# The V product of an attention kernel cut into two column halves, and a reordered start

## The diff under test

The V product of the preceding step is no longer made in one piece at the end of a step. It is made in two halves of 256 queries, one behind each of the step's two max units with their scores; for the first key tile of a half it is still one piece of 512, behind the first unit. At the start, the three W matrices are turned behind the eighth max unit instead of ahead of the first, into a bank of the ring, and ScalarE copies them after its work on the second sequence. The first max rows are turned before unit 18 instead of unit 20, and SyncE sends them ahead of the load of the second stack and of the stores of the second sequence's parts, where they had been behind these.

```diff
@@ -52,6 +52,7 @@
     HS2 = NT // 2
     HALF = T // 2
     BANK = 512
+    QCOLS = BANK // 2
     PARTS = 2
     SIDE = P // 2
     PROD_ROWS = PARTS * PARTS * D
@@ -337,6 +338,9 @@
             for c, w in enumerate((mu_r, mu_k)):
                 sp.dma_start(columns[:, 2 + c:3 + c], w.rearrange("(c o) -> c o", o=1)).then_inc(columns_landed[1], 16)
 
+            sp.wait_ge(ring_drained, 1)
+            store_max_rows(0, 0)
+
             sp.wait_ge(parts_stored[0], 6 * 16)
 
             sp.wait_ge(pool_rows_set, 2 * BUF - 1)
@@ -348,9 +352,6 @@
             for i, which in enumerate((1, 0)):
                 sp.wait_ge(pool_low_set, i + 1)
                 store_part(1, which, 1)
-
-            sp.wait_ge(ring_drained, 1)
-            store_max_rows(0, 0)
 
             sp.wait_ge(parts_stored[1], 6 * 16)
 
@@ -391,11 +392,6 @@
                 tr = nc.tensor.transpose(ring_ps[:, t // TC, (t % TC) * P:(t % TC + 1) * P], x_sb[:, t, :], ident[:, :])
                 if t % TC == TC - 1:
                     tr.then_inc(x_turned, 1)
-
-            pe.wait_ge(w_landed, 3 * 16)
-            for i in range(3):
-                tr = nc.tensor.transpose(max_ps[:, 1, 1, i * P:(i + 1) * P], w_sb[:, i, :], ident[:, :])
-            tr.then_inc(w_turned, 1)
 
             def max_half(e, buf, half):
 
@@ -424,16 +420,21 @@
                                  q_stack[at:at + ALL_ROWS, j % BUF, half, h % 2, :].bitcast(F32R),
                                  start=True, stop=True, tile_position=(at, 0)).then_inc(ring_filled, 1)
 
-            def weigh(n, s, j, last=False):
+            def weigh(n, s, j, side_of, last=False):
 
                 tile = s % HS
+                if tile == 0 and side_of == 1:
+                    return
 
                 pe.wait_ge(ring_drained, fill_rank(n, GH * s + GH - 1, last) + 1)
+                columns_of = slice(0, BANK) if tile == 0 else slice(side_of * QCOLS, (side_of + 1) * QCOLS)
                 for h in range(GH):
-                    mm = nc.tensor.matmul(ring_ps[VW * h:VW * (h + 1), RING, :],
-                                          v_aug[:, j % BUF, tile, h, :], probs[:, s % 2, h, :],
-                                          start=(tile == 0), stop=(tile == HS - 1), tile_position=(0, VW * h))
-                mm.then_inc(pv_done, 1)
+                    mm = nc.tensor.matmul(ring_ps[VW * h:VW * (h + 1), RING, columns_of],
+                                          v_aug[:, j % BUF, tile, h, :], probs[:, s % 2, h, columns_of],
+                                          start=(tile == 0), stop=(tile == HS - 1 and side_of == 1),
+                                          tile_position=(0, VW * h))
+                if tile == 0 or side_of == 1:
+                    mm.then_inc(pv_done, 1)
 
             def turn_attention(tile, groups=range(GPB)):
 
@@ -572,20 +573,19 @@
                             score_tile(n, u, j, first, last)
                             if last and s >= FREE:
                                 beside_last_group((s - FREE) * (GH + 1) + u % GH)
-                    if s == 1:
-                        pe.wait_ge(v_staged, n + 1)
-                    if s % HS == 1 and not (first and s == 1):
-
-                        pe.wait_ge(acc_saved, 2 * n + s // HS)
-                    if s > 0:
-                        weigh(n, s - 1, j, last)
-                    elif not first:
-                        weigh(n - 1, STEPS - 1, j - 1)
+                        if part == 0 and s == 1:
+                            pe.wait_ge(v_staged, n + 1)
+                        if part == 0 and s % HS == 1 and not (first and s == 1):
+
+                            pe.wait_ge(acc_saved, 2 * n + s // HS)
+                        if s > 0:
+                            weigh(n, s - 1, j, part, last)
+                        elif not first:
+                            weigh(n - 1, STEPS - 1, j - 1, part)
                     if last and s >= FREE:
                         beside_last_group((s - FREE) * (GH + 1) + GH)
 
 
-            pe.wait_ge(w_scaled, 2)
             pe.wait_ge(dve_rows_set, 1)
             pe.wait_ge(pool_rows_set, 1)
 
@@ -593,14 +593,23 @@
                 if e < GH:
 
                     pe.wait_ge(head_landed[MAX_ORDER[e]], 2 * PARTS * 16)
-                if e == UNITS * (LEAD - 1):
+                if e == 2 * GH:
+
+                    pe.wait_ge(high_set, FIRST)
+                    pe.wait_ge(low_set, FIRST)
+                    pe.wait_ge(w_landed, 3 * 16)
+                    for i in range(3):
+                        tr = nc.tensor.transpose(ring_ps[:, 1, i * P:(i + 1) * P], w_sb[:, i, :], ident[:, :])
+                    tr.then_inc(w_turned, 1)
+                if e == GUNITS // 2 + 2:
 
                     pe.wait_ge(max_split, SPLITS)
+                    turn_max(0, 0)
+                if e == UNITS * LEAD - 1:
 
                     pe.wait_ge(high_set, FIRST + 2)
-                    pe.wait_ge(low_set, FIRST)
                     pe.wait_ge(whole_set, 2)
-                    turn_max(0, 0)
+                    pe.wait_ge(w_scaled, 2)
                 if e >= 2:
 
                     pe.wait_ge(max_taken, e - 1)
@@ -614,7 +623,8 @@
                 for j in range(1, BUF + 1):
                     group(k * BUF + j, j, k + ((j + 1) // BUF + 1))
             group(NG - 1, (NG - 1) % BUF, 0, last=True)
-            weigh(NG - 1, STEPS - 1, (NG - 1) % BUF, last=True)
+            for side_of in range(2):
+                weigh(NG - 1, STEPS - 1, (NG - 1) % BUF, side_of, last=True)
 
 
             pe.wait_ge(early_scaled, 1)
@@ -660,15 +670,15 @@
                 for a in range(PARTS):
                     turn_q_rows(h, a)
 
-            act.wait_ge(w_turned, 1)
-            nc.scalar.activation(w_T[:, 0:2, :].rearrange("p i c -> p (i c)"), max_ps[:, 1, 1, 0:2 * P], ACT.Identity)\
-                .then_inc(w_scaled, 1)
-            nc.scalar.activation(w_T[:, 2, :], max_ps[:, 1, 1, 2 * P:3 * P], ACT.Identity, scale=0.5).then_inc(w_scaled, 1)
             act.wait_ge(x_turned, 2 * B)
             for which in (1, 0):
                 high_part(1, which)
                 nc.scalar.activation(qk_whole[:, which, :], turned_x(1), ACT.Identity,
                                      scale=columns[:, which:which + 1]).then_inc(whole_set, 1)
+            act.wait_ge(w_turned, 1)
+            nc.scalar.activation(w_T[:, 0:2, :].rearrange("p i c -> p (i c)"), ring_ps[:, 1, 0:2 * P], ACT.Identity)\
+                .then_inc(w_scaled, 1)
+            nc.scalar.activation(w_T[:, 2, :], ring_ps[:, 1, 2 * P:3 * P], ACT.Identity, scale=0.5).then_inc(w_scaled, 1)
 
             def copy_turned(half, rank):
                 nc.scalar.activation(max_turned[:, half, :].bitcast(F32R), ring_ps[0:MAXROWS, slot(rank), 0:P],
```

## What the kernel has to compute

```python
def reference(inputs, rotation, entangle, W_r, W_k, W_v, mu_r, mu_k):
    # attention: x is (B=2, T=1024, 128), seen as (B, H=16, T, D=8)
    q, k, v = x * rotation, x * entangle, x
    scores = einsum('bhid,bhjd->bhij', q, k) / sqrt(8)
    x = layernorm(x + einsum('bhij,bhjd->bhid', softmax(scores), v))
    # channel mixing: x_prev is x shifted by one token
    xr = mu_r * x + (1 - mu_r) * x_prev
    xk = mu_k * x + (1 - mu_k) * x_prev
    out = sigmoid(xr @ W_r.T) * (square(relu(xk @ W_k.T)) @ W_v.T)
    return layernorm(x + out)
```

## The kernel as it stood

| | us |
|---|---|
| median of 3 runs (lowest, highest) | 443.48 (443.38, 444.04) |
| the profiled execution's own time | 442.26 |
| its span in the profile | 440.4 |
| TensorE busy in matmuls | 400.5 (91%) |
| VectorE busy | 350.3 (80%) |
| ScalarE busy | 297.5 (68%) |
| V products, L433, all of them | 137.9 |

### One profiled run, no edit

The page is one execution under the profiler, slowest core; times in us unless marked ns, Lnnn a source line. Parts: engine busy times, 40 slices in busy tenths (PEclk is TensorE's granted clock), DMA queues, the critical chain, the costliest instruction groups (busy, mean ns, idle before and its releaser), DMA issues.

```text
span 440.4 us, 7395 instructions
## 1 busy us (share of the span) xinstructions
PE 400.5 (91%) x2237; PEld 158.8 (36%) x2237; DVE 350.3 (80%) x414; ACT 297.5 (68%) x580; POOL 42.8 (10%) x88
## 2 busy tenths in 40 slices
PE   4399299999999999999969999999999999999954
PEld 3144133333333333333323333333333333454423
DVE  4399388889888989888857898889898887756666
ACT  3400177878788888888857887888888787556561
POOL 9510000000000000000000000000000000022321
PEclk9999999999999999999979999999999999999996
DMA  4467120002001100110021000100000000000020
GB/s 125 87 207 228 49 70 19 1 15 70 17 0 29 63 11 1 35 62 5 0 60 45 4 0 25 62 15 1 1 2 3 0 4 0 3 0 1 0 72 25
DMA packets 9790, 15.64 MB, mean 36 GB/s; under 512 B 1497, under 2 KB 6489, under 8 KB 9305
## 3 DMA queue, kind: packets, MB, share of 16 engines
q1 hardware_dynamic: 9272, 14.88, 11.3%
q10 hardware_dynamic: 480, 0.26, 0.3%
HBM read 8.59 MB, written 5.24 MB: 31 GB/s over the span
## 4 chain that ended last, share of the span: by engine, by line
PE 84%; DVE 6%; DMA 3%; ACT 2%; issue 2%; ACTq 2%; POOL 0%; POOLq 0%; SPq 0%; DVEq 0%
PE max_ps L404 32%; PE ring_ps L433 29%; PE ring_ps L422 17%; DVE neg_max L774 3%; PE max_ps L452 2%; DMA q_stack<-max_turned 2%; ACTq L646 2%; ACT probs L728 1%; PE ring_ps L413 1%; PE max_ps L493 1%; PE max_ps L484 1%; DMA x_sb<-in_L_attn_inputs_dram 1%; PE max_ps L476 1%; PE ring_ps L476 0%; DVE qk_parts L862 0%
## 5 line engine op out<-in xcount | busy, mean ns | idle before, releaser
L774 DVE TENSOR_REDUCE neg_max<-max_ps 128x1 f32<-128x1024 f32 x256 | 301.6, 1220 | 59.6 <-PE max_ps L404 59.6
L728 ACT ACTIVATE probs<-ring_ps 128x512 f32<-128x512 f32 x512 | 268.6, 603 | 85.3 <-PE ring_ps L422 83.6
L422 PE MATMUL ring_ps<-q_stack,k_stack 64*128 64x512 f32 x512 | 206.5, 471 | 0.5
L404 PE MATMUL max_ps<-k_stack,q_stack 62*128 62x512 f32 x512 | 175.6, 464 | 21.4 <-DMA q_stack<-max_turned 7.8
L433 PE MATMUL ring_ps<-probs,v_aug 128*32 128x512 f32 x1024 | 137.9, 611 | 0.0
L404 PEld LDWEIGHTS max_ps<-k_stack,q_stack 62*128 62x128 f32 x512 | 82.5, 199 | 149.7 <-DVE neg_max L774 121.3
L422 PEld LDWEIGHTS ring_ps<-q_stack,k_stack 64*128 64x128 f32 x512 | 85.9, 187 | 54.3 <-ACT probs L728 47.2
L997 POOL TENSOR_TENSOR max_high<-neg_max,no_max 128x16 bf16<-128x16 f32 x16 | 3.5, 222 | 334.6 <-DVE neg_max L774 334.6
L433 PEld LDWEIGHTS ring_ps<-probs,v_aug 128*32 128x32 f32 x1024 | 20.2, 108 | 32.1 <-ACT probs L728 14.0
L674 ACT ACTIVATE max_turned<-ring_ps 32x128 fp32r<-32x128 f32 x16 | 4.3, 267 | 28.6 <-PE ring_ps L413 28.6
L1036 POOL TENSOR_TENSOR rstd<-var_eps,minus_half 128x4 f32<-128x4 f32 (+1 forms) x10 | 9.0, 899 | 41.5 <-DVE var_eps L831 41.5
(11 more groups left out here) (68 smaller groups left out, 124.3 us busy)
## 6 DMA issues: line engine op xcount, KB each, us to landing
k_stack<-k_parts SPq DMA_DIRECT2D x28, 128.0 KB
q_stack<-q_parts SPq DMA_DIRECT2D x28, 128.0 KB
k_parts<-qk_parts SPq DMA_DIRECT2D x4, 512.0 KB, 4.4
q_parts<-qk_parts SPq DMA_DIRECT2D x8, 256.0 KB, 4.8
x_sb<-in_L_attn_inputs_dram SPq DMA_DIRECT2D x4, 256.0 KB, 4.1
out_dram<-o_sb SPq DMA_DIRECT2D x3, 256.0 KB, 2.3
k_stack<-qk_parts SPq DMA_DIRECT2D x8, 64.0 KB
q_stack<-max_turned SPq DMA_DIRECT2D x32, 8.0 KB
```

The source lines that it names most:

```text
L404: mm = nc.tensor.matmul(max_ps[:, e % 2, half, :], q_stack[first:first + MAX_ROW, buf, tile // HS2, h % 2, tile % HS2 * P:(tile % HS2 + 1) ...
L422: nc.tensor.matmul(ring_ps[:, slot(fill_rank(0, u, last)), :], k_stack[at:at + ALL_ROWS, j % BUF, h % 2, tile * P:(tile + 1) * P].bitcast( ...
L728: nc.scalar.activation(probs[:, s % 2, SCORE_ORDER[h], :], ring_ps[:, slot(fill_rank(0, u, last)), :], ACT.Exp, scale=SCALE).then_inc(ring ...
L774: nc.vector.tensor_reduce(neg_max[:, tile // (NT // 2), column:column + 1], max_ps[:, e % 2, :, :].rearrange("p k t -> p (k t)"), AX.X, AL ...
```

## A guess before measuring

The prediction took VectorE's 2.35 us of reductions as the floor of a 2.45 us step; 443.5 us less 17.5 in the middle, with 0 net at the start, gave 426 us, between 414 and 440.

## Measured

Change in run time: +2.0%.

The kernel became slower: 452.12 us (450.91 to 453.25, 4 runs) against 443.43 us of the kernel before on the same chip (442.55 to 444.04), a ratio of 1.0196, with a 95% interval of 1.0162 to 1.0230. The profiled execution took 451.03 us, with a span of 449.2 us, 8.8 us longer than the 440.4 us of before.

A forecast was written before the change was run, and what follows sets the result against it.

The forecast's parts named there:

- the cost of a half product and the length of a step: Middle of the run: a half V product takes 0.6 us, a step of one key tile 2.45 us instead of 2.61.
- TensorE would keep slack: Middle steps: TensorE's own sum grows by about 0.15 us a step, but it has slack to take this.
- the floor: Middle steps: VectorE's reduction of two max tiles, 2.35 us, becomes the lower bound of a step.
- The rival by which the kernel would have been slower: Middle steps: halves of nearly 0.8 us make TensorE the limit, about 2.7 us a step, 453 us; chance of slower 0.12.
- in some 109 of the 128 steps: Steps other than the first 8 and last 11: each 0.16 us shorter, 17.5 us off in all.
- 0 net: Start: the 7.81 us wait goes, but second-half max rows wait for the queue; step 8 starts at about the old time.
- the last 11 steps: End of the run: these steps have no max tiles, so no gain was counted for them.

## Afterwards

### Why the prediction was wrong

The main cause: the change made two new waits on TensorE, and each ate a gain. At the start one wait of 7.8 us for the first max rows became one of 14.9 us for the second; with SyncE's old order of the DMAs put back alone the changed kernel took 443.1 us instead of 452.1. In the middle, the 0.15 us that each step gained went into a wait for the copy of the single V accumulator, once in eight steps; with only the first V product of each half moved behind the second max unit it took 436.5 us. With both it took 426.6 us. The start makes 7.0 of the 8.8 us by which the changed kernel's profiled execution is longer than that of the kernel before; the wait in the middle is the larger part, 15.6 us, of what the forecast of 426 us missed.

**Right: the cost of a half product and the length of a step; the reason only in part.** The prediction took a half product at 0.6 us and a step at 2.45 us instead of 2.61. Measured were 0.64 and 2.46 us. It gave as the reason that the undivided product kept VectorE and ScalarE from their next tiles, and this held: VectorE's gap of 0.25 us a step went, ScalarE's idle time fell from 0.54 to about 0.40 us, and the scores and max tiles of a step, which had taken TensorE 1.62 us (203.09 to 204.71), took twice 0.66 (201.15 to 201.81). It further held that TensorE would keep slack and that VectorE's two reductions, 2.35 us, would be the floor. The rows speak against this. VectorE's reductions come 1.23 us apart, as the tiles do, though two that stood ready had taken 2.35 us together, 1.13 us apart: VectorE waits for its tiles. On TensorE 0.57 us for a half and 0.66 us for the unit behind it make up the whole 1.23, with no idle time of the matmuls between. This points to TensorE as the limit, which no run tested by itself; that the forecast of the step came so close is then in part luck. The rival by which the kernel would have been slower, halves of 0.8 us that make TensorE the limit at about 2.7 us a step, named a time of 453 us; that this is close to the measured one is chance, since a half took 0.64 us.

**Wrong: 0.16 us off "in some 109 of the 128 steps", 17.5 us.** The sum counted equal steps and did not look at the one in eight at which the accumulator changes hands. There is one PSUM bank for the V sums, and the next half's first V product must wait until ScalarE has copied them. That copy stands in ScalarE's order behind the exponentials of the step before and the first of this one. In the kernel before, two max units with their scores stood between the last old V product and the first new one, and the matmuls had no idle time ahead of the new one. In the changed kernel only one unit is left between them. The copy starts at 213.52, TensorE waits 1.02 us until it may go on at 214.24, and ScalarE and VectorE, fed by TensorE behind that wait, then idle 1.18 and 1.53 us. Eight steps took 21.26 us, 1.58 more than eight times 2.46; before they took 21.20. Moving that one product behind the second unit made them 20.16 us and the kernel 15.6 us faster, close to the whole gain of 17.5 us that the prediction had counted on.

The Trainium skill, Perfetto Trace Analysis, advises under "Optimizing Tensor Performance", "Matmuls", that independent groups of matmuls rotate through different PSUM banks, so that the copy of one group overlaps the matmuls of the next. The trace agrees in this: with a single bank the copy of 0.59 us left TensorE idle for 1.02 us. A second accumulator bank was not tried, nor a copy that stands earlier in ScalarE's order.

**Wrong: "0 net" at the start.** The prediction expected the first scores earlier (they came at 43.94 instead of 52.48) and all of this given back, so that the second half would start at about the old time. It saw that the queue's work would begin at about 41 us and that the second max rows would stand behind it. It took its end, about 71 us, as the end of the issue of the third stack's load (70.5 us measured), and thereby let the rows go out and land at about the old time. But issued is not landed: the rows went out at 70.60, and the scores that need them started 10.2 us later, at 80.82; TensorE had run out of other work at 65.9. In the kernel before, the load had been issued by 60.2 us, and the DMA engines' busy share, 0.12 from 65 to 70 us, was down to 0.02 from 70 to 75; the rows behind the load went out at 70.35, and the scores of the second half started at 75.29 without a wait. The term was mis-sized by 7 us: the first copy of the sums came at 86.04 instead of 79.07. The new start alone, with the V product in one piece again, took 449.6 us against 442.9, so this loss does not need the halves. Windows of the changed kernel in this stretch (span; busy us and count of PE, PEld, DVE, ACT, POOL; granted clock; mean DMA share; GB/s):

```profile
65.00:70.00 5.00, 0.88 (x12) 0.16 (x8) 1.56 (x2) 1.12 (x3) 0.00 (x0) 0.76 0.35 104
70.00:75.00 5.00, 0.00 (x0) 0.00 (x0) 0.00 (x0) 0.00 (x0) 0.00 (x0) 0.50 0.13 51
75.00:80.00 5.00, 0.00 (x0) 0.00 (x0) 0.00 (x0) 0.00 (x0) 0.00 (x0) 0.50 0.12 49
```

For ten microseconds nothing computes, and the DMA still moves 50 GB/s at a busy share of 0.12 to 0.13 of the 16 engines, which is what two engines, always busy, would show (2/16 = 0.125). The single DMA packets in the trace say the same: from 72 to 78 us two are under way on average, most of them of 4,096 bytes, the length of a row of Q's stack, and the 32 packets of 512 bytes that carry the max rows move only from 79.3 to 80.2 us. In the kernel before, such packets moved from 71.7 to 72.6 us, beginning 1.3 us behind their issue. So the load was still on its way long after its last issue, and the max rows moved only at its end.

The Trainium skill, DMA: Bandwidth & Descriptors, section "Why a DMA increments its semaphore by 16 and not by 1", says that a copy is spread over the largest number of engines up to 16 that divides the slowest dimension of both sides, and on these queues over the lowest-numbered ones. The load of Q's stack has a slowest dimension of 2 on its source side, and the max rows go to 2 partitions; by that rule both would use the same two engines, and the measured share of 0.12 to 0.13 agrees. The packets in the trace do not name their engines, so that the two are the same is an inference, and no run spread the load over more of them.

**Wrong: the last 11 steps come out even.** The prediction counted no gain for them, as they have no max units, and no loss either. The last part, from the copy that closes the group before the last one to the last copy, took 63.73 us with halves and 61.18 us with the product in one piece: 2.6 us lost. With the first product of a half moved behind the second unit it took 62.73 us, so 1.0 us of this is one more wait for the copy, and 1.6 us stay with the halves. A likely reason, not tested by itself, is that there is no max unit to feed in between, while two halves hold TensorE longer than one whole product (2 x 0.57 against 0.99 us).

With both new waits taken away, and the 1.6 us in the last part kept, the kernel took 426.64 us, so the forecast of 426 us was the time of a kernel in which the change made no new wait. Its parts were less exact than its sum: the middle gave 15.6 us instead of 17.5 (266.15 us from the first copy to the one ahead of the last part, against 281.75), and 1.4 us gained up to the first copy nearly cancel the 1.6 us.

### What to carry to other kernels

A gain per step must be followed to the step that differs: where an accumulator changes hands, count what still stands between its last write, its copy and its next first write, since work pulled ahead shortens just that distance. When a small transfer is moved to the head of an ordered queue, everything that was ahead of it now stands ahead of the next small one; price that by when the bulk lands, not by when it was issued. Two gains, each eaten by a wait of its own, look like one failed idea: here a row that comes once every eight steps, the copy of the sums, split the time by stage and told the two apart. A step of the forecast length does not show that the engine named as its limit is the limit; look whether that engine's work comes end on end or only as it is fed.

### What the hardware showed unexpectedly

The long wait also cost clock. The granted clock is the speed that TensorE is allowed, as a share of its full 2.4 GHz. With TensorE idle from 65.9 us on, it read 0.76 as the mean from 65 to 70 us and 0.50, the lower of its two levels, 1.2 GHz, from 70 to 80. The first half product after the wait took 1.08 us instead of 0.64:

```profile
81.97 1.08 PE L432 MATMUL ring_ps<-probs,v_aug 128*32 128x256 f32 x8
```

The clock was 1.00 again from 85 us on. The step behind the wait took 4.12 us (80.82 to 84.94) instead of 2.46, so an estimate from these rows puts about 1.7 of the 7 us down to the clock and the rest to the wait.

For the kernel before, the reading at this point cannot be trusted. It is 1.00 all through the wait of 7.8 us, but that trace holds no record of the clock ahead of 58.8 us, and the max tile behind the wait took 0.79 us, as the one at 80.82 did with the clock at 0.50; in the middle of the run, at 1.00, one takes 0.49. In the kernel with both edits, the late first product and SyncE's old order, the reading is 0.50 from 20 to 52 us, and its first max tile behind the same wait took 0.79 us as well. Where a reading and the duration of a known matmul differ, the duration decides.
